# Weighing of a whole group's probabilities in one run of matmuls, from five buffers

## The diff under test

The order of TensorE's instructions changes and the number of probability buffers grows from three to five. The scores are made as before. The weighing, which was done after the scores of every second step for the two steps before, is now done after the scores of the first step of a group, for all four steps of the group before. The last group keeps a split: its first two steps are weighed after the scores of step 30, the third after those of step 31, the last behind the loop. The two new buffers are the first gates array and a new SBUF array together with a free part of v1; each buffer is given as two halves of two heads.

```diff
+        extra = sb("extra", [P, 2 * HALF])
...
-        probs = [probs_pair[:, 0], probs_pair[:, 1],
-                 gates[1][:].rearrange("p t c -> p (t c)").rearrange("p (h t) -> p h t", h=4)]
...
+        def two_heads(area):
+            return area.rearrange("p (h t) -> p h t", h=2)
+        def halves(whole):
+            return [whole[:, 2 * jj:2 * jj + 2] for jj in range(2)]
+        probs = [halves(probs_pair[:, 0]), halves(probs_pair[:, 1]),
+                 *([two_heads(area[:, 2 * jj:2 * jj + 2].rearrange("p t c -> p (t c)")) for jj in range(2)] for area in gates),
+                 [two_heads(extra[:]), two_heads(spare[:, 3 * HALF + NC * C + P:5 * HALF + NC * C + P])]]
+        probs[2], probs[3] = probs[3], probs[2]
...
                 for j in range(4):
                     last = pe.matmul(ps[OA][32 * j:32 * j + 32, 0:HALF], v2[:, kt, 4 * (grp % 4) + j, :],
-                                     probs[n % 3][:, j, :], start=(kt == 0), stop=(kt == NT - 1), skip_group_check=True)
+                                     probs[n % len(probs)][j // 2][:, j % 2, :], start=(kt == 0), stop=(kt == NT - 1), skip_group_check=True)
...
                 if n == len(STEPS) - 1:
                     weigh(n - 1)
-                elif n % 2 == 0 and n > 0:
+                elif n == len(STEPS) - 2:
                     weigh(n - 2)
                     weigh(n - 1)
+                elif kt == 0 and n > 0:
+                    for older in range(n - 4, n):
+                        weigh(older)
...
-                    act.activation(probs[n % 3][:, 2 * jj:2 * jj + 2, :], ps[bank][:].rearrange("p (h t) -> p h t", h=2),
+                    act.activation(probs[n % len(probs)][jj], ps[bank][:].rearrange("p (h t) -> p h t", h=2),
                                    ACT.Exp).then_inc(evacuated[bank], 1)
```

## The program it belongs to

```python
def _L0_xattn_ref(q, k, v, W_q, b_q, W_k, b_k, W_v, b_v, W_o, b_o):
    qh = split_heads(q @ W_q + b_q)      # 16 heads of 16, 512 queries
    kh = split_heads(k @ W_k + b_k)      # 512 keys
    vh = split_heads(v @ W_v + b_v)
    score = jnp.einsum('bhqd,bhkd->bhqk', qh, kh) / jnp.sqrt(jnp.float32(hd))
    attn = jax.nn.softmax(score, axis=-1)
    out = jnp.einsum('bhqk,bhkd->bhqd', attn, vh)
    return out.transpose(0, 2, 1, 3).reshape(B, T, D) @ W_o + b_o
```

## The kernel as it stood

| what | value |
|---|---|
| time before, median of 3 runs (lowest to highest) | 199.39 us (199.32 to 199.43) |
| profiled execution, its own time | 198.86 us |
| its span on the slowest core (all cores) | 197.0 us (196.1 to 197.0) |
| busy over the span: PE, DVE, ACT, POOL | 92%, 71%, 55%, 20% |
| stretch 130 to 160 us: PE, DVE, ACT busy | 30.0, 26.8, 22.9 us of 30 |
| stretch 170 to 180 us: PE, DVE, ACT busy | 9.45, 5.97, 8.42 us of 10 |
| granted TensorE clock from 130 to 190 us | 1.00 of full speed |

### Profiler output for the unedited kernel

One profiled execution on the slowest core, in us unless ns is written; L12 is line 12 of the kernel. 1 busy time (PEld: TensorE's weight loads), 2 busy tenths in 40 slices (PEclk: granted clock), 3 DMA queues, 4 the chain that ended last, 5 costly groups with the idle time before them and its releaser, 6 DMA issues.

```text
span 197.0 us, 3761 instructions; the slowest of 8 cores (196.1 to 197.0 us)
## 1 busy us (share of the span) xinstructions
PE 182.2 (92%) x1413; PEld 137.1 (70%) x1413; DVE 140.7 (71%) x343; ACT 108.3 (55%) x221; POOL 40.2 (20%) x59
## 2 busy tenths in 40 slices
PE   0899999999999999999989989999999999999970
PEld 0788888888988889888879864535555555656640
DVE  0457667698885958668787765998988889361483
ACT  4399746657236461452511638456777877585442
POOL 8200960000000870000530003385033000000000
PEclk9999999999999999999999999999999999999997
DMA  6991794000200599307100023120130000000002
GB/s 131 288 313 67 271 283 115 5 2 0 89 21 0 90 124 130 86 3 232 34 5 0 0 55 67 42 67 14 47 84 17 2 0 4 1 0 3 0 0 106
DMA packets 9234, 13.78 MB, mean 70 GB/s; under 512 B 1280, under 2 KB 6080, under 8 KB 9088
## 3 DMA queue, kind: packets, MB, share of 16 engines
q1 hardware_dynamic: 8624, 13.14, 27.0%
q0 software_dynamic: 160, 0.26, 0.6%
q10 hardware_dynamic: 432, 0.13, 0.3%
HBM read 9.83 MB, written 0.52 MB: 53 GB/s over the span
## 4 chain that ended last, share of the span: by engine, by line
PE 77%; DVE 11%; ACT 4%; DMA 3%; issue 2%; SPq 1%; ACTq 0%; POOL 0%; DVEq 0%; POOLq 0%
PE ps_PJ L246 20%; PE ps_OA L556 8%; PE ps_T L246 6%; PE ps_T L545 5%; PE ps_S L330 4%; PE ps_S L526 4%; PE ps_OA L375 3%; PE ps_OB L375 3%; DVE rowmax L1175 3%; PE ps_PJ L545 2%; PE ps_S L246 2%; PE ps_T L382 2%; PE ps_OB L372 2%; PE ps_S L382 2%; DMA arena<-in_w_vg_first 2%; PE ps_OA L341 2%
## 5 line engine op out<-in xcount | busy, mean ns | idle before, releaser
L1175 DVE TENSOR_REDUCE rowmax<-ps_S 128x1 f32<-128x512 f32 x43 | 27.9, 682 | 2.6 <-PE ps_S L526 2.6
L971 ACT ACTIVATE arena<-ps_T 128x512 f32<-128x512 f32 x33 | 18.4, 594 | 4.7 <-PE ps_T L545 4.7
L1029 DVE SCALAR_TENSOR_TENSOR arena<-arena 128x512 f32<-128x512 f32 x16 | 12.2, 764 | 7.3 <-ACT arena L847 7.3
L846 ACT ACTIVATE arena<-ps_PJ 128x512 f32<-128x512 f32 x16 | 9.7, 606 | 12.6 <-PE ps_PJ L246 12.6
L545 PE MATMUL ps_T<-arena,keys_area 98*128 98x256 bf16 x86 | 15.9, 273 | 0.4 <-ACT arena L971 0.3
L526 PE MATMUL ps_S<-keys_area,arena 96*128 96x512 bf16 x43 | 16.0, 382 | 0.1
L1175 DVE TENSOR_REDUCE rowmax<-ps_PJ 128x1 f32<-128x512 f32 x21 | 14.3, 682 | 1.1 <-PE ps_PJ L526 1.1
L770 POOL MEMSET keys_area<- 2x8192 bf16 x1 | 6.9, 6919 | 36.8 <-DVE wqk_lo L1024 36.8
L246 PE MATMUL ps_PJ<-ta_hi,wqk_hi 128*128 128x512 f32 x32 | 13.3, 415 | 0.0
L556 PE MATMUL ps_OA<-arena,v 128*32 128x256 f32 x176 | 12.9, 386 | 0.0
L246 PE MATMUL ps_PJ<-ta_lo,wqk_hi 128*128 128x512 f32 x32 | 12.6, 392 | 0.0
(11 more groups left out here) (313 smaller groups left out, 494.7 us busy)
## 6 DMA issues: line engine op xcount, KB each, us to landing
keys_area<-arena SPq DMA_DIRECT2D x12, 128.0 KB, 5.9
arena<-arena SPq DMA_DIRECT2D x22, 64.0 KB, 2.6
keys_area<-in_w_vg SPq DMA_DIRECT2D x2, 512.0 KB, 6.8
keys_area<-in_w_qk SPq DMA_DIRECT2D x2, 512.0 KB, 6.6
arena<-in_w_out SPq DMA_DIRECT2D x2, 512.0 KB, 5.0
arena<-in_w_spec SPq DMA_DIRECT2D x1, 1024.0 KB, 5.1
arena<-in_x_turned SPq DMA_DIRECT2D x2, 256.0 KB, 4.7
arena<-in_w_vg_first SPq DMA_DIRECT2D x2, 256.0 KB, 5.0
```

The costliest lines, as they stand in the source:

```text
L846: act.activation(e_part[:, side, :], ps[PJ[side]][:], ACT.Exp)
L971: act.activation(probs[n % 3][:, 2 * jj:2 * jj + 2, :], ps[bank][:].rearrange("p (h t) -> p h t", h=2), ACT.Exp).then_inc(evacuated[bank], 1)
L1029: dve.scalar_tensor_tensor(dst, e_part[:, side, :], 1.0, r_part[:, side, :], ALU.min, ALU.add).then_inc(evacuated[PJ[side]], 1)
L1175: dve.tensor_reduce(dst, ps[bank][:], X, ALU.max).then_inc(evacuated[bank], 1)
```

## Expected

TensorE paced the groups, VectorE close behind; the joined run would make VectorE the limit, 6.65 us a group. Five periods +2.9, loop start +0.1, last eight steps +0.4: +3.4 us, 202.7 us, range 200.4 to 204.6.

## Measured

The edit cost 1.7% of the run time.

The changed kernel takes 202.94 us (median of 5 runs), the kernel before 199.43 us beside it: ratio 1.0169, 95% interval 1.0152 to 1.0186. It is 3.5 us slower. One of the changed kernel's five runs took 223.2 us, with the cores of one die at a granted clock of 0.82 in place of 1.00; the ratio goes by the other four.

What follows compares the result with a forecast made beforehand.

Steps and rivals of the forecast that it cites:

- the starved ring: During a group's joined run of weighing no score is made and VectorE has only three banks: 0.57 us more a group.
- the dropped switch: Joining two runs of weighing saves TensorE one change from scores to weighing per group, estimated at 0.2 us.
- VectorE would idle 1.05 us a group: Behind each joined run VectorE has 1.65 us of work, but the next scores by query end 2.7 us after its start.
- VectorE's other work: Per group with scores by query: 8 reductions about 0.64 us apart and 0.45 us to normalise, 5.6 us in all.
- the five periods up to step 24: Groups from step 4 to step 24, each 6.65 us, 0.57 us more than before: 2.9 us lost.
- the last eight steps: ScalarE sets the pace there and starves through the doubled runs at steps 24 and 28: about 0.4 us more.
- The start of the loop: No run at step 2 and a longer one at step 4 about cancel: +0.1 us.
- The strongest way to the other side: Banked work covers the long run, TensorE still bounds groups, each saved switch returns 0.2 us: 198.3 us; faster 0.10.

## Afterwards

### Why the prediction was right in sign and sum, with two terms that cancel

The main cause, shown: while TensorE weighs four steps in one run of 1.86 us it makes no scores, VectorE lives on three banks and stands idle for 1.19 us behind a run, and as it, and not TensorE, then paces the rest of the group, a group takes 6.50 us instead of 6.07. That is 2.47 of the 3.5 us. With VectorE's reductions halved in both kernels this part is gone: the five groups take 30.46 us with the change and 30.49 without, and the change costs 1.4 us in all. The other 1.00 us is lost from step 24 on, where no scores by query are left, and halving doesn't give it back (18.23 against 17.17 us).

- The prediction said slower, by 3.4 us, 202.7 us in all. Measured: 3.5 us, 202.94 us. That the starved ring costs more than the dropped switch gives was right. That the sum came within 0.1 us is luck: it had the groups 0.4 us too high and the end 0.6 us too low.
- It said that VectorE would idle 1.05 us a group, with 1.65 us of work left when the run starts and the next scores ready 2.7 us after that. It idles 1.19: 1.36 us of work were left, and the next reduction began 2.54 us after the start of the run, which lasted 1.86 us and not 2.0. Both terms were about 0.2 to 0.3 us too high, so their difference was near.
- It said that VectorE's other work is 5.6 us a group, from reductions 0.64 us apart. This step was mis-sized: I halved the 1.29 us of two reductions, but neighbours overlap, and four of them span 2.48 us in the chain, 0.60 us apart. Eight are 4.8, with 0.45 for the normalising 5.3 us. A group is then 6.5 us, and not 6.65.
- So the five periods up to step 24 cost 2.47 us, and not 2.9. In one of them the rows of maxima came late (0.20 us over the 6.50); another, the one with the turning of step 23, grew from 6.42 to 6.98.
- It gave the last eight steps 0.4 us. They cost 1.00, which is the term missed by most: 0.86 of it lies in the run at step 24 (1.86 us, before 1.00) ahead of the output projection of the first half. I had let ScalarE set the pace there; but TensorE goes from that run straight into 2.5 us of projection, so the added run is on the path. With pairs of steps from step 22 on this stretch fell from 18.22 to 17.19 us, though an additional run at step 22 and later rows took half of it back, and the kernel (202.94 us, ratio 1.0142) can't be told from the changed one.
- The start of the loop was said to cancel, at +0.1 us; it is +0.03. The reason is another than the one given (no run at step 2, a longer one at step 4): ahead of the run at step 4 TensorE waits 0.84 us for the rows of maxima, whose transfer stands behind six others in SyncE's queue.
- The strongest way to the other side supposed that the ring's backlog covers the run. It did not. But the gain that it named is real: without VectorE's limit and with the rows in the run a group with one run takes 5.79 us and with two runs 6.07, 0.28 us for the dropped switch against my 0.2, for which I had named no row.
- The prediction missed the second limit. The rows of maxima, which the scores by key of the next group need, are sent behind the run and land up to 3.7 us after its end. With one score moved into the run, which shortened undisturbed groups to 6.22 us, late rows made those between 6.95 and 7.22 us long, and the kernel took 203.58 us. With VectorE's reductions halved they hold back the gain of the dropped switch: making them in the run gave 1.9 us (200.11 to 198.23; 1.3 us in the five groups by the traces). The result isn't told from the halved kernel before, at 198.73 us, but that is a sum: groups 1.36 us shorter in all and an end 1.01 us longer. Alone the late rows don't matter: with only the rows moved the groups stayed at 6.50 us and the ratio at 1.0154.
- ScalarE's wait for the sums, up to 2.03 us a group, is not the cause: with only the rows moved it fell to 0.54 us and the groups stayed at 6.50 us.

The five buffers themselves cost nothing: with weighing in pairs and five buffers the kernel took 199.72 us, ratio 0.9992 (0.9969 to 1.0015). Not tried was a fourth bank for VectorE's ring; the steps use all eight.

### What to carry to other kernels

Before work is joined into a longer uninterrupted run on one engine, compare the run with what the other engines' rings hold: banks times the spacing of their instructions, here at most 3 times 0.60 us, against the run and the restart behind it, 2.54 us. When the second engine is nearly as busy as the first, as here (26.8 against 30.0 us of a stretch), its idle gap is hardly slack: 0.73 us more of it a group made it the first. Look at what is issued behind the run: a small transfer that was hidden can be the next limit, and then shortening the first wait need not show in the time. And compare the parts as well as the times: two kernels of equal time here differed by 1.4 us in one part and by 1.0 us, the other way, in the next.

### What the runs showed of the hardware

- Two reductions of 128x512 each last 0.68 us but start 0.60 us apart: the spacing, not the mean of one, is the price in a sum.
- A switch between full-width scores and weighing in four column groups has a price on TensorE: two runs of 16 matmuls take 1.00 us each and one of 32 takes 1.86, the first scores after a run take 0.33 us in the chain where others take 0.22, and the two matmuls that turn the sums back take 0.37 us right behind a run and 0.22 between scores. The Trainium skill, "TensorEngine Tiling (Array Packing)", section "Key Properties", says that a change of the tiling mode drains TensorE; the 0.28 us a group agrees with it, though no run here sets the drain apart.
- A transfer of 2 KB from SBUF to SBUF took 1.64 to 2.59 us in the chains, from the end of its issue to landing, and its queue's issue of 0.6 us for each transfer adds to it: ahead of step 4 six other transfers, of 64 KB each, stood before it and took 3.8 us to issue.
